# The delta recurrence of layer 2 in pairs of steps, its bases and sums on TensorE, and its coefficients through DRAM

## The chip, the cores and the metric

One Trainium2 chip, all 8 cores. Every core runs the same program; the time is that of the slowest core, in microseconds (us) on the device, from the first to the last instruction and what lies around them. TensorE multiplies matrices, VectorE and ScalarE work on tiles element by element, GpSimd is a slower helper beside VectorE, SyncE issues transfers. Each engine works through its own queue in order; semaphores tie the queues together.

## The reference, cut to what matters

A network of four layers. The change touches the attention of layer 2, a recurrence over 512 steps, for 16 heads of 8 lanes each; q and k have unit length per head:

```python
def step(state, qkv):
    q_t, k_t, v_t = qkv
    v_old = jnp.einsum('bhd,bhde->bhe', k_t, state)
    delta = jnp.clip(v_t - v_old, -CLAMP, CLAMP)
    update = jnp.clip(BETA * k_t[..., :, None] * delta[..., None, :], -CLAMP, CLAMP)
    state = state + update
    m = jnp.max(jnp.abs(state), axis=(-2, -1), keepdims=True)
    state = jnp.where(m > STATE_CAP, state * 0.9, state)
    o = jnp.clip(jnp.einsum('bhij,bhj->bhi', state, q_t), -CLAMP, CLAMP)
```

with BETA 0.9, CLAMP 1 and STATE_CAP 10. Beside it the layer has 8 small experts (128 to 512 to 128, GELU between), whose weighted sum is `g`.

## The kernel before, in words

Lanes (16 heads x 8) lie on the 128 partitions, the 512 steps along the free dimension. Since `v_old` is a sum over earlier steps of (k_s . k_t) x delta_s x BETA, a step needs only the inner products of keys ("gram") and the earlier deltas.

`delta_project` (line 1412) makes k, q and v by TensorE, takes lengths by a product with `same_head`, normalises on VectorE (lines 1484 to 1487) and spreads the key's lanes into `keys` (line 1449). GpSimd prepares `spread` and `gather` (lines 1430, 1432).

`delta_and_experts` (line 1494) walks 32 chunks of 16 steps on VectorE. Of a step: line 1589 clips the remainder `r` to the delta; a filler follows; line 1603, a scan of 2, adds the delta's share to the next step's remainder; line 1610 adds it to the up to 30 later ones of a window of two chunks. The fillers of a chunk are the states of the chunk before (line 1549, eight scans of 16 at line 1554, the maximum at 1556) and the base for the chunk after next (lines 1568, 1573, 1598), 14 in all. GpSimd makes outer products of keys (line 1632), TensorE sums them over lanes (1653) and ScalarE copies them into a ring of 6 `gram` tiles (1692). The experts go behind the grams: up products (1667), GELU (1705), down products (1678), weighting (1715), and GpSimd's sum into `g` (1644). Line 1311 loaded their weights earlier. The stage ends when the highest state (1621 to 1625) tells whether the slow form with shrinking has to run, `delta_with_shrinking`. `delta_output` (line 1815 on) multiplies states by q and sums.

The order on each engine is written out by hand: `chain.mark` signals one more VectorE operation, `dve.wait_ge(dve_done, n)` waits for its n-th. What frames a step:

```python
chain.mark(nc.vector.tensor_scalar(share, k.r[:, t:t + 1], -CLAMP, CLAMP, ALU.max, ALU.min))
clipped = chain.n
if s < len(fillers):
    chain.mark(fillers[s]())
dve.wait_ge(dve_done, clipped)
```

Of the kernel before, what the change touches and what calls it, by code (L numbers as in the profile page):

```python
# [7 lines left out]
F32 = mybir.dt.float32  # L8
# [16 lines left out]
E = 8  # L25
# [1351 lines left out]
WINDOW = 2 * CHUNK  # L1377
RING = 6
PIECES = 2
PER_EXPERT = CHUNKS // E  # L1380
BETA, CLAMP, STATE_CAP, SHRINK = 0.9, 1.0, 10.0, 0.9
NEAR_CAP = 9.99


class DeltaWork:


    def __init__(self, nc, ctx):
# [5 lines left out]
        self.steps = sb("steps", [P, 3, S])  # L1394
        self.delta = self.steps[:, 0, :]
        self.r = self.steps[:, 2, :]
        self.q = sb("q", [P, S])
        self.key = sb("key", [P, S])
        self.keys = sb("keys", [P, DN, S])
        self.states = sb("states", [P, CHUNKS, DN, CHUNK])  # L1400
        self.of_head = sb("of_head", [P, H])
        self.same_head = sb("same_head", [P, P])
        self.spread = sb("spread", [P, DN, P])
# [7 lines left out]

def delta_project(nc, c, k):

    with ExitStack() as ctx:
        st = Stage(nc, ctx, "p2")
        (filled, made, moved, squared, summed, rooted, dve_done, key_ready, spread_made, act_spread,
         dve_spread, negated) = st.sems(
            "filled", "made", "moved", "squared", "summed", "rooted", "dve_done", "key_ready", "spread_made",
            "act_spread", "dve_spread", "negated")
        names = "kqv"  # L1420
# [3 lines left out]
        length = st.sb("length", [P, 2, S])  # L1424
        with nc.Block() as block:
            @block.gpsimd
            def _(pool):

                lane_of = c.ident[:].rearrange("p (h d) -> p d h", d=DN).unsqueeze(3)
                nc.gpsimd.tensor_copy(k.spread[:].rearrange("p d (h e) -> p d h e", e=DN),  # L1430
                                      lane_of.broadcast_to([P, DN, H, DN])).then_inc(filled, 1)
                nc.gpsimd.memset(k.gather[:], 0.0).then_inc(filled, 1)

            @block.tensor
            def _(pe):
# [4 lines left out]
                for i in range(2):  # L1440
                    pe.wait_ge(squared, i + 1)
                    nc.tensor.matmul(c.ps[3 + i][:], k.same_head[:], square[:, i, :], start=True,
                                     stop=True).then_inc(summed, 1)
                pe.wait_ge(filled, 2)
                pe.wait_ge(key_ready, 1)
                pe.wait_ge(moved, 3)
                pe.wait_ge(rooted, 2)
                for d in range(DN):
                    nc.tensor.matmul(c.ps[d][:], k.spread[:, d, :], k.key[:], start=True,
# [3 lines left out]
            def _(act):  # L1453
                act.wait_ge(loaded, 16 * n_loads)
                for i, n in enumerate(names):
# [3 lines left out]
                nc.scalar.activation(k.r, k.v[:], ACT.Copy, scale=-1.0).then_inc(negated, 1)  # L1459
                for i, n in enumerate("kq"):  # L1460
                    nc.scalar.activation(square[:, i, :], raw[n][:], ACT.Square).then_inc(squared, 1)
                for i in range(2):
                    act.wait_ge(summed, i + 1)
                    nc.scalar.activation(length[:, i, :], c.ps[3 + i][:], ACT.Sqrt).then_inc(rooted, 1)
                for d in range(0, DN, 2):
                    act.wait_ge(spread_made, d + 1)
                    nc.scalar.activation(k.keys[:, d, :], c.ps[d][:], ACT.Copy).then_inc(act_spread, 1)

            @block.vector
            def _(dve):  # L1470
# [4 lines left out]
                                                 k.of_head[:].unsqueeze(2).broadcast_to([P, H, DN])))  # L1475
                dve.wait_ge(filled, 2)
# [3 lines left out]
                chain.link(nc.vector.tensor_scalar(diagonal, k.of_head[:].unsqueeze(1).broadcast_to([P, DN, H]), -BETA,  # L1480
                                                   None, ALU.mult))
                for i, (n, to) in enumerate((("k", k.key), ("q", k.q))):
# [3 lines left out]
                    dve.wait_ge(moved, i + 1)  # L1486
                    nc.vector.tensor_tensor(to[:], raw[n][:], length[:, i, :], ALU.mult).then_inc(key_ready, 1)
                for d in range(1, DN, 2):
                    dve.wait_ge(spread_made, d + 1)
                    nc.vector.tensor_copy(k.keys[:, d, :], c.ps[d][:]).then_inc(dve_spread, 1)  # L1490
# [3 lines left out]
def delta_and_experts(nc, c, k):  # L1494
# [9 lines left out]
    with ExitStack() as ctx:  # L1504
        st = Stage(nc, ctx, "d2")
        (outer_ready, gram_made, gram_copied, dve_done, chunk_done, over_found, turned_over, up_done, gelued, down_done,
         scaled, added, marked) = st.sems(
            "outer_ready", "gram_made", "gram_copied", "dve_done", "chunk_done", "over_found", "turned_over", "up_done",
            "gelued", "down_done", "scaled", "added", "marked")
        outer = st.sb("outer", [P, 2, CHUNK, WINDOW])  # L1510
        gram = st.sb("gram", [P, RING, CHUNK, WINDOW])
        minus_beta = st.sb("minus_beta", [P, P])
        change = st.sb("change", [P, DN, CHUNK])
        one = st.sb("one", [P, CHUNK])
        given = st.sb("given", [P, DN, CHUNK])
        base = st.sb("base", [P, CHUNK])
        peak = st.sb("peak", [P, CHUNKS])
# [3 lines left out]
        weighted = st.sb("weighted", [P, 2, QB, D])  # L1521
        gram_banks = (6, 7)
        rows = CHUNK // PIECES

        def steps(t, j, n=CHUNK):
            return t[:, j * CHUNK:j * CHUNK + n]

        def pair(first, step):

            return bass.AP(tensor=k.steps[:].tensor, offset=k.steps[:].offset + first, ap=[[3 * S, P], [step, 2]])  # L1530

        def width(j):
# [1150 lines left out]
```

## Time and profile before

| what | value |
|---|---|
| median of 3 runs | 951.15 us (950.74 to 951.57) |
| the profiled execution | 951.9 us, span of its slowest core 950.1 us |
| spans of the 8 cores | 943.9 to 950.1 us |
| mean granted clock of TensorE | 0.816 to 0.825 of 2.4 GHz |
| busy on that core | TensorE 662.0, VectorE 625.7, ScalarE 338.3, GpSimd 150.4 us |
| recurrence, first to last step | 436.8 to 694.3 us |

A row of a group view reads: line, engine, operation, output <- inputs, sizes (partitions x elements) and count | busy us, mean ns of one | idle before, and who ended it. PE is TensorE, PEld its weight load, DVE VectorE, ACT ScalarE, POOL GpSimd, SPq SyncE's queue. The granted clock is 1.00 at 2.4 GHz and 0.50 at 1.2 GHz.

### The profile page before, as it was taken

How to read it: one execution, taken by the hardware profiler on the slowest of the kernel's cores; microseconds unless marked ns; L12 is line 12 of the kernel's file. 1: busy time of each engine (PE TensorE's matmuls, PEld its weight loads, DVE VectorE, ACT ScalarE, POOL GpSimd, SP SyncE). 2: the span in 40 equal slices, each digit the busy share in tenths (PEclk: the TensorE clock that was granted, in tenths of full speed). 3: DMA queues.
4: the chain of work that ended last, by engine and by line, in shares of the span. 5: the costliest groups of instructions: out<-in, count | busy, mean ns of one | idle time of the engine just before them, and what ended most of it. 6: DMA issues, size and time to landing. Idle time of an engine off the chain costs nothing. (4 is left out here: it accounts for less than half of the span.)

```text
span 950.1 us, 13615 instructions; the slowest of 8 cores (943.9 to 950.1 us)
## 1 busy us (share of the span) xinstructions
PE 662.0 (70%) x3962; PEld 389.6 (41%) x3962; DVE 625.7 (66%) x3098; ACT 338.3 (36%) x787; POOL 150.4 (16%) x229
## 2 busy tenths in 40 slices
PE   1599799999589996257353545365044899995996
PEld 0344346666355665112131323144012556653564
DVE  4866256665446783347999999999963557631643
ACT  2245356554445563124102211122002446663221
POOL 0100024443213331104102201211012100000000
PEclk9999799999785999559666775778566859995999
DMA  4320575000200000320000000000002510000000
GB/s 122 73 65 0 85 140 177 1 2 1 53 1 1 1 2 7 110 69 1 1 1 1 0 1 1 1 0 1 1 6 72 151 50 2 1 1 1 1 1 11
DMA packets 32042, 28.90 MB, mean 30 GB/s; under 512 B 6704, under 2 KB 27600, under 8 KB 31840
## 3 DMA queue, kind: packets, MB, share of 16 engines
q1 hardware_dynamic: 31968, 28.03, 12.2%
q8 instruction: 32, 0.52, 0.2%
q14 instruction: 42, 0.34, 0.1%
HBM read 27.72 MB, written 5.55 MB: 35 GB/s over the span
## 5 line engine op out<-in xcount | busy, mean ns | idle before, releaser
L1610 DVE SCALAR_TENSOR_TENSOR l_steps<-d_gram,l_steps 128x30 f32<-128x30 f32 (+3 forms) x510 | 129.0, 253 | 0.0
L1653 PE MATMUL ps<-d_outer,d_minus_beta 128*128 128x512 f32 (+1 forms) x64 | 52.8, 947 | 105.8 <-ACT d_gram L1692 66.5
L889 POOL TENSOR_SCALAR a_probs<-a_probs,a_rinv 128x512 f32<-128x512 f32 (+3 forms) x128 | 76.6, 612 | 147.5 <-DVE a_rinv L1075 147.5
L1603 DVE TENSOR_TENSOR_SCAN l_steps<-d_gram,l_steps 128x2 f32<-128x2 f32 x511 | 84.1, 165 | 1.8
L1692 ACT ACTIVATE d_gram<-ps 128x512 f32<-128x512 f32 (+1 forms) x32 | 18.9, 591 | 175.6 <-DVE l_steps L1610 168.9
L1589 DVE TENSOR_SCALAR l_steps<-l_steps 128x1 f32<-128x1 f32 x512 | 74.0, 144 | 2.1 <-ACT d_gram L1692 1.9
L1653 PEld LDWEIGHTS ps<-d_outer,d_minus_beta 128*128 128x128 f32 x64 | 15.0, 276 | 139.1 <-issue 88.6
L931 PE MATMUL ps<-a_KT,a_QT 64*128 64x512 f32 (+3 forms) x256 | 69.0, 598 | 2.5 <-ACT a_probs L1002 1.0
L1554 DVE TENSOR_TENSOR_SCAN l_states<-d_one,l_states,d_change 128x16 f32<-128x16 f32 x248 | 69.6, 281 | 0.3
L1062 DVE TENSOR_REDUCE a_top<-ps 128x1 f32<-128x512 f32 x64 | 41.4, 686 | 36.9 <-PE ps L931 36.9
L942 PE MATMUL ps<-ident,a_probs 128*128 128x128 f32 x416 | 62.0, 289 | 4.5 <-ACT a_PT L1015 3.2
L942 PEld LDWEIGHTS ps<-ident,a_probs 128*128 128x128 f32 x416 | 45.6, 144 | 44.0 <-POOL a_probs L889 38.5
L955 PE MATMUL ps<-a_PT,a_V 128*64 128x128 f32 x832 | 61.8, 287 | 0.0
L1002 ACT ACTIVATE a_probs<-ps,a_top 128x512 f32<-128x512 f32 x64 | 43.4, 683 | 41.0 <-DVE a_top L1062 41.0
L2379 ACT ACTIVATE a_PT<-ps 128x512 f32<-128x512 f32 (+1 forms) x96 | 45.4, 527 | 34.8 <-PE ps L2223 22.6
L955 PEld LDWEIGHTS ps<-a_PT,a_V 128*64 128x64 f32 x832 | 45.3, 140 | 11.9 <-issue 11.8
L1002 ACT ACTIVATE a_probs<-a_biased,a_top 128x128 f32<-128x128 f32 (+3 forms) x64 | 35.4, 554 | 34.3 <-DVE a_top L1057 34.2
L1057 DVE CUSTOM_DVE_ANT_0 a_biased<-ps,bias,a_null_s 128x128 f32<-128x128 f32 (+3 forms) x64 | 32.7, 548 | 20.5 <-PE ps L931 20.3
L1632 POOL TENSOR_TENSOR d_outer<-l_key 128x512 f32<-128x512 f32 (+1 forms) x32 | 33.0, 1042 | 58.4 <-PE ps L1653 35.5
L1090 DVE COPY a_PT<-ps 128x512 f32<-128x512 f32 (+3 forms) x64 | 37.1, 580 | 6.8 <-PE ps L942 6.8
L1678 PEld LDWEIGHTS ps<-l_w,d_hT 128*128 128x128 f32 x256 | 38.4, 236 | 7.5 <-issue 5.6
L1678 PE MATMUL ps<-l_w,d_hT 128*128 128x128 f32 x256 | 37.7, 318 | 1.5 <-ACT d_hT L1705 1.5
(391 smaller groups left out, 1345.3 us busy)
## 6 DMA issues: line engine op xcount, KB each, us to landing
copies<-table SPq DMA_DIRECT2D x1, 5120.0 KB, 34.8
bias<-copies SPq DMA_DIRECT2D x4, 1024.0 KB, 12.8
l_w<-in_L_ffn_W_dram SPq DMA_DIRECT2D x16, 256.0 KB, 5.9
bias<-in_all_latents_dram SPq DMA_DIRECT2D x8, 256.0 KB, 5.2
l_wg<-in_L_ffn_wg_dram SPq DMA_DIRECT2D x8, 192.0 KB, 5.1
l_wu<-in_L_ffn_wu_dram SPq DMA_DIRECT2D x8, 192.0 KB, 4.9
l_wd<-in_L_ffn_wd_dram SPq DMA_DIRECT2D x8, 192.0 KB, 5.1
a_wq<-in_L_attn_Wq_dram SPq DMA_DIRECT2D x2, 512.0 KB, 4.4
```

The source lines that it names most:

```text
L889: nc.gpsimd.tensor_scalar(probs[:, n % PROBS, 0:width], probs[:, n % PROBS, 0:width], rinv[:, n:n + 1], 1.0, ALU.mult, ALU.mult).then_inc( ...
L931: nc.tensor.matmul(c.ps[n % S_BANKS][:, 0:a.keys(m) * P], queries, keys, start=True, stop=True).then_inc(scored, 1)
L942: last = nc.tensor.transpose(c.ps[T_BANK + side][:, k * P:(k + 1) * P], probs[:, n % PROBS, k * P:(k + 1) * P], c.ident[:])
L955: last = nc.tensor.matmul(c.ps[O_BANK + group % 2][DH * side:DH * (side + 1), (m % GROUP) * P:(m % GROUP + 1) * P], a.values(w, m, side, k ...
L1002: nc.scalar.activation(probs[:, n % PROBS, 0:width], src, ACT.Exp, bias=top[:, n:n + 1], scale=-1.0 if a.bias is not None else 1.0, accum_ ...
L1554: pieces.append(lambda d=d, start=start: nc.vector.tensor_tensor_scan(k.states[:, j, d, :], one[:], change[:, d, :], start, ALU.mult, ALU. ...
L1589: chain.mark(nc.vector.tensor_scalar(share, k.r[:, t:t + 1], -CLAMP, CLAMP, ALU.max, ALU.min))
L1603: chain.mark(nc.vector.tensor_tensor_scan(pair(S + t + 1, S), row[:, s:s + 2], pair(t, 2 * S + 1), 0.0, ALU.mult, ALU.add))
L1610: last = nc.vector.scalar_tensor_tensor(out=k.r[:, rest], in0=row[:, s + 2:n], scalar=share, in1=k.r[:, rest], op0=ALU.mult, op1=ALU.add)
L1653: nc.tensor.matmul(c.ps[gram_banks[j % 2]][:, 0:CHUNK * width(j)], minus_beta[:], outer[:, j % 2, :, 0:width(j)], start=True, stop=True).t ...
L1678: last = nc.tensor.matmul(c.ps[4 + d % 2][:, q * P:(q + 1) * P], hT[:, d % 2, f, q * P:(q + 1) * P], k.w2[:, d, f, :], start=f == 0, stop= ...
L2379: nc.scalar.activation(PT[:, late % 2, hl, part_at[part]:part_at[part] + widths[part]], c.ps[exp_banks[n % 3]][:, 0:widths[part]], ACT.Exp ...
```

## The change

Steps go in 256 pairs. For each pair, one scan on VectorE runs over three rows of a `terms` line (minus the first delta, the first delta's effect on the second, the second delta): each row sums the terms that the earlier pairs left, adds the base and clips it by `bounds`, through `min(term - state, bound)`. A 2x3 product (`share` to the next pair) and an update of the pairs after it (`later`) write the new terms. The filler stands between scan and product, and the update of pair p - 1 behind the product of pair p. The base no longer comes from VectorE: after each chunk ScalarE copies the deltas out (`kept`), TensorE turns them, adds their outer product to a running state, VectorE masks it (`masked`, at the chunk's third pair), TensorE multiplies it with the keys (`based`), ScalarE copies it into `terms` (`base_copied`, waited for at the chunk's seventh pair). The grams of the first two chunks are made as before, in halves; the others come as products of masked keys (`fill`, 8 a block of 128 steps), are written to DRAM by SyncE, 8 writes a block, and read back, spread over lanes, one load a chunk, into a ring of 4. States are made 64 steps at a time. TensorE sums `g`.

The diff, cut to its core:

```diff
+PAIR = CHUNK // 2
+COUPLES = S // 2
+LAG = 6
+WIDE = PAIR + LAG
+BASE = 2 * (WIDE - 1) + 1
+CUT = BASE + 1
+SLOTS = CUT + 1
+TERM_RING = 64
+RING = 4
+EARLY = 2
+GROUP_STEPS = 64
+def sources(t):
+    return t if t < LAG else LAG + (t - LAG) % PAIR
+        self.terms = sb("terms", [P, LAG + TERM_RING, 3, SLOTS])
+        self.bounds = sb("bounds", [P, LAG + 2 * PAIR, 3, SLOTS])
...
@@ delta_project, gpsimd
+                nc.gpsimd.memset(bounds[:], OPEN).then_inc(cleared, 1)
+                nc.gpsimd.memset(terms[:], 0.0).then_inc(cleared, 1)
+                nc.gpsimd.memset(bounds[:, :, 0, BASE:], CLAMP).then_inc(opened, 1)
+                nc.gpsimd.memset(bounds[:, :, 2, BASE:], CLAMP).then_inc(opened, 1)
+                for t in range(LAG + PAIR):
+                    at = BASE - 2 * sources(t) - 1
+                    for part, value in ((terms, OPEN), (bounds, 0.0)):
+                        rows = part[:, t:t + 1] if t < LAG else part[:, t::PAIR]
+                        nc.gpsimd.memset(rows[:, :, 0:2, at:at + 1], value).then_inc(opened, 1)
@@ delta_project, tensor: behind the lengths
+                nc.tensor.matmul(c.ps[5][:, 0:COUPLES], k.minus_beta[:], product[:], start=True,
+                                 stop=True).then_inc(linked, 1)
+                for q in range(QB):
+                    last = nc.tensor.transpose(c.ps[6][:, q * P:(q + 1) * P], k.key[:, q * P:(q + 1) * P], c.ident[:])
...
@@ delta_and_experts, sync
+                for m in range(EARLY, CHUNKS):
+                    b, i = divmod(m, PER_BLOCK)
+                    if i == 0 or m == EARLY:
+                        sp.wait_ge(gram_copied, fill_number(b, fills))
+                        for w in range(b * PER_BLOCK, (b + 1) * PER_BLOCK):
+                            at = w % PER_BLOCK
+                            sp.dma_start(
+                                bass.AP(tensor=c.grams.tensor, offset=c.grams.offset + w * H * CHUNK * wide,
+                                        ap=[[wide, CHUNK], [CHUNK * wide, H], [1, wide]]),
+                                block_gram[CHUNK * at:CHUNK * (at + 1), :, 3 * PAIR * at:3 * PAIR * at + wide]
+                            ).then_inc(written, 16)
+                        sp.wait_ge(written, 16 * PER_BLOCK * (b + 1))
+                    if m >= RING:
+                        sp.wait_ge(batch_done, m - RING + 1)
+                    sp.dma_start(gram[:, m % RING].rearrange("p s t -> p (s t)"),
+                                 bass.AP(tensor=c.grams.tensor, offset=c.grams.offset + m * H * CHUNK * wide,
+                                         ap=[[CHUNK * wide, H], [0, DN], [1, CHUNK * wide]])
+                                 ).then_inc(gram_loaded[m % RING], 16)
@@ delta_and_experts, vector
+                def share(p, first, n):
...
+                    to = bass.AP(tensor=terms[:].tensor,
+                                 offset=terms[:].offset + term_at(first) * 3 * SLOTS + BASE - 2 * (first - p),
+                                 ap=[[(LAG + TERM_RING) * 3 * SLOTS, P], [1, 2], [3 * SLOTS - 2, n], [SLOTS, 3]])
...
+                    return nc.vector.tensor_tensor(
+                        to, coefs, both(p).unsqueeze(2).unsqueeze(3).broadcast_to([P, 2, n, 3]), ALU.mult)
...
+                        scan_at = chain.n
+                        if i == 2 and m >= 1:
+                            dve.wait_ge(gathered, m)
...
+                            nc.vector.tensor_tensor(gathered_state[:], c.ps[state_bank][:, 0:P], k.same_head[:],
+                                                    ALU.mult).then_inc(masked, 1)
+                        elif group >= 0 and not (i == 0 and m % PER_GROUP == 0):
...
+                                chain.mark(filler(group, n_filler))
...
+                        if p + 1 < COUPLES:
+                            chain.mark(share(p, p + 1, 1))
+                        if p > 0:
+                            parts = later(p - 1)
+                            for part in parts:
...
+                                    chain.mark(share(p - 1, *part))
+                        ready = chain.n
+                        dve.wait_ge(dve_done, ready)
...
+                for d in range(0, DN, 2):
+                    for kind in range(3):
+                        chain.mark(filler(group, 3 * d + kind))
+                        chain.link(filler(group, 3 * (d + 1) + kind))
@@ delta_and_experts, tensor, chunk m
+                        nc.tensor.matmul(c.ps[turn_bank][rows_of(m - 1), 0:P], k.delta[:, two_chunks(m - 1)], c.ident[:],
+                                         start=True, stop=True).then_inc(turned, 1)
+                        for n in downs_of(m - 1):
+                            add_up(n)
...
+                        nc.tensor.matmul(c.ps[state_bank][:, 0:P], k.turned_key[rows, (m - 1) % 2, b * P:(b + 1) * P],
+                                         turned_delta[rows, :], start=m == 1, stop=True).then_inc(gathered, 1)
+                    for x, n in enumerate(downs_of(m)):
...
+                        nc.tensor.matmul(c.ps[base_bank][:, 0:3 * n], gathered_state[:],
+                                         k.key3[:, rows, :].rearrange("p n c -> p (n c)"), start=False,
+                                         stop=True).then_inc(based, 1)
+                    for n in ups_of(m):
...
+                    for b, n in fills_of(m):
+                        fill(b, n)
@@ delta_and_experts, scalar, ahead of the chunks
+                for j in range(H // 4):
+                    nc.scalar.activation(own_key[:, j, :], k.key[:], ACT.Copy, scale=own_head[:, j:j + 1]).then_inc(
+                        masked_keys, 1)
+                    copy_half(j)
+                for n in range(fills):
+                    copy_fill(0, n)
```

`ups_of(m)` gives two up products a chunk to chunk 4, then one; `downs_of(m)` two down products in chunks 3 to 5, then one; `fills_of(m)` two fills in the third to sixth chunk of a block, for the next block.

## Rows read from the trace of the kernel before

**Rows 1.** The page: the span, and VectorE's line of the 40 slices.
```profile
span 950.1 us, 13615 instructions; the slowest of 8 cores (943.9 to 950.1 us)
...
DVE  4866256665446783347999999999963557631643
```

**Rows 2.** Windows view, all engines: stretch, busy (x count), granted clock, DMA share, GB/s.
```profile
436.80:694.30 257.50, 115.46 (x381) 64.54 (x380) 254.51 (x1993) 46.59 (x96) 40.20 (x38) 0.69 0.00 1
662.00:690.00 28.00, 0.00 (x0) 0.00 (x0) 27.59 (x248) 0.00 (x0) 0.00 (x0) 0.50 0.00 1
```

**Rows 3.** Windows view of line 1589 (the clip) alone: one instruction a step.
```profile
436.80:694.30 257.50, 73.95 (x512) 0.69 0.00 1
662.00:690.00 28.00, 8.94 (x63) 0.50 0.00 1
```

**Rows 4.** Tile views of VectorE's operations: count, ns min/median/max, first and last start.
```profile
L1603 DVE TENSOR_TENSOR_SCAN l_steps<-d_gram,l_steps x511: 129/146/1006, 437.0 to 694.0; 128x2 f32<-128x2 f32 x171
...
L1549 DVE TENSOR_TENSOR d_change<-l_keys,l_steps x32: 279/282/1359, 449.0 to 694.4; 128x128 f32<-128x128 f32 x32
...
L1554 DVE TENSOR_TENSOR_SCAN l_states<-d_one,l_states,d_change x248: 229/241/1274, 457.4 to 696.7; 128x16 f32<-128x16 f32 x124
...
L1554 DVE TENSOR_TENSOR_SCAN l_states<-d_one,d_change x8: 173/180/182, 449.5 to 453.3; 128x16 f32<-128x16 f32 x8
...
L1568 DVE TENSOR_TENSOR d_given<-l_keys,l_states x60: 202/211/1000, 454.2 to 685.5; 128x64 f32<-128x64 f32 x60
L1573 DVE TENSOR_REDUCE d_base<-d_given x60: 235/244/256, 455.0 to 686.4; 128x8 f32<-128x64 f32 x60
...
L1556 DVE TENSOR_REDUCE d_peak<-l_states x32: 264/272/286, 453.7 to 697.0; 128x1 f32<-128x128 f32 x32
```

**Rows 5.** Timeline of VectorE: start, us, line; a step, and a stalled filler.
```profile
501.31 0.15 DVE L1589 TENSOR_SCALAR l_steps<-l_steps 128x1 f32<-128x1 f32 x1
501.49 0.16 DVE L1603 TENSOR_TENSOR_SCAN l_steps<-d_gram,l_steps 128x2 f32<-128x2 f32 x1
501.56 0.23 DVE L1610 SCALAR_TENSOR_TENSOR l_steps<-d_gram,l_steps 128x15 f32<-128x15 f32 x1
501.71 0.15 DVE L1589 TENSOR_SCALAR l_steps<-l_steps 128x1 f32<-128x1 f32 x1
...
503.57 1.27 DVE L1554 TENSOR_TENSOR_SCAN l_states<-d_one,l_states,d_change 128x16 f32<-128x16 f32 x1
```

**Rows 6.** Timeline of GpSimd at the same moment.
```profile
503.54 1.26 POOL L1644 TENSOR_TENSOR g<-g,d_weighted 128x512 f32<-128x512 f32 x1 [26.90 <-ACT d_weighted L1715]
```

**Rows 7.** SyncE's queue: issue times by tile view and timeline; then us to landing.
```profile
L1311 SPq DMA_DIRECT2D l_w<-in_L_ffn_W_dram x16: 357/596/2949, 392.9 to 406.5; - x16
...
392.85 3.20 SPq L1311 DMA_DIRECT2D l_w<-in_L_ffn_W_dram  x7
...
392.85 14.39 SPq L1311 DMA_DIRECT2D l_w<-in_L_ffn_W_dram  x16
...
l_w<-in_L_ffn_W_dram SPq DMA_DIRECT2D x16, 256.0 KB, 5.9
...
out_dram<-x SPq DMA_DIRECT2D x1, 256.0 KB, 2.3
```

**Rows 8.** Windows view as above: TensorE idle since 498.3, and busy throughout.
```profile
502.00:506.00 4.00, 0.14 (x1) 0.14 (x1) 4.00 (x21) 3.77 (x9) 2.46 (x3) 0.54 0.00 0
...
554.00:562.00 8.00, 8.00 (x40) 5.77 (x41) 7.93 (x73) 0.60 (x1) 0.00 (x0) 0.82 0.00 1
```

**Rows 9.** Timeline of TensorE at full clock: four up products, four down products.
```profile
644.42 3.60 PE L1667 MATMUL ps<-xnT,l_w 128*128 128x512 f32 x8
...
653.07 3.84 PE L1678 MATMUL ps<-l_w,d_hT 128*128 128x128 f32 x32 [1.47 <-ACT d_hT L1705]
```

**Rows 10.** Groups of ScalarE: a tiny operation, and a copy of 128 columns.
```profile
L1007 ACT ACTIVATE a_null_weight<-a_null_less 128x2 f32<-128x2 f32 x32 | 6.0, 187 | 0.0
...
L1015 ACT ACTIVATE a_PT<-ps 128x128 f32<-128x128 f32 x8 | 2.0, 254 | 0.0
```

**Rows 11.** Timeline of the projection stage: VectorE's copy beside GpSimd's memset.
```profile
409.30 1.66 DVE L1474 COPY l_same_head<-l_of_head 128x128 f32<-128x128 f32 x1
409.93 0.95 POOL L1432 MEMSET l_gather<- 128x1024 f32 x1
```

**Rows 12.** Timeline of VectorE: the last operation of the stage.
```profile
698.31 0.14 DVE L1625 TENSOR_SCALAR l_over<-d_highest 1x1 int32<-1x1 f32 x1
```

More of the change, by code:

```diff
@@ L1409, in __init__, with couples @@
         self.over = sb("over", [1, 1], I32)
+def couples(t):
+    return t.rearrange("p (n two) -> p n two", two=2)
 def delta_project(nc, c, k):
@@ L1491, in delta_project @@
+                chain.wait()
         st.end()
@@ L1520, in delta_and_experts @@
         hT = st.sb("hT", [P, 2, f_tiles, S])
[L1521 to L1532, printed above, removed]
-            return WINDOW if j + 1 < CHUNKS else CHUNK
-        def rounds(e):
-            first = RING + PER_EXPERT * e
-            return range(0, RING) if e < 0 else range(min(first, CHUNKS), min(first + PER_EXPERT, CHUNKS))
@@ new lines, in later, with filler @@
+                def later(p):
+                    first, end = p + 2, min(PAIR * (p // PAIR) + WIDE, COUPLES)
+                    wrap = next((t for t in range(first + 1, end) if term_at(t) < term_at(t - 1)), end)
+                    done = []
+                    if first < end:
+                        done.append((first, wrap - first))
+                    if wrap < end:
+                        done.append((wrap, end - wrap))
+                    return done
+                def filler(group, n):
+                    d, kind = divmod(n, 3)
+                    steps = slice(group * GROUP_STEPS, (group + 1) * GROUP_STEPS)
+                    if kind == 0:
+                        return nc.vector.tensor_tensor(change[:, d % 2, :], k.keys[:, d, steps], k.delta[:, steps], ALU.mult)
+                    if kind == 1:
+                        start = k.states[:, d, group * GROUP_STEPS - 1:group * GROUP_STEPS] if group > 0 else 0.0
+                        return nc.vector.tensor_tensor_scan(k.states[:, d, steps], one[:], change[:, d % 2, :], start,
+                                                            ALU.mult, ALU.add)
+                    at = group * DN + d
+                    return nc.vector.tensor_reduce(peak[:, at:at + 1], k.states[:, d, steps], AX, ALU.max,
+                                                   apply_absolute_value=True)
@@ new lines, in _ @@
+                for u in range(halves):
+                    pe.wait_ge(outer_ready, u + 1)
+                    wait_bank(u)
+                    nc.tensor.matmul(bank_of(u)[:, 0:PAIR * wide], k.minus_beta[:], outer[:, u % 2], start=True,
+                                     stop=True).then_inc(gram_made, 1)
+                pe.wait_ge(masked_keys, 4)
+                for n in range(fills):
+                    fill(0, n)
+                pe.wait_ge(c.delta_in.experts_loaded, 16 * k.n_expert_loads)
```

514 lines of the change are left out of this document (326 added, 188 removed).

## The prediction

> **What bounds the kernel now.** I looked first at the page: the slowest core spans 950.1 us, and VectorE's line of the slices shows a block of nines in its middle [rows 1]. That block is the delta recurrence of layer 2. The windows view over 436.8 to 694.3 us shows VectorE busy for 254.5 of 257.5 us while TensorE is busy for less than half, ScalarE for a fifth, and no transfer runs [rows 2]. So 27% of the span hangs on VectorE's queue alone. The same stretch asked for line 1589 alone gives 512 steps, 0.503 us each; the later stretch in which GpSimd does nothing [rows 2] gives 28.0 / 63 = 0.444 us [rows 3]. The timeline shows why: in one step a clip, a scan of 2, and an update of up to 30 follow each other, 0.40 us from clip to clip, a filler adding little [rows 5]; but a scan of 16 that starts at 503.57 lasts 1.27 us instead of its median 0.241 [rows 4, 5], just while GpSimd runs `g<-g,d_weighted` for 1.26 us [rows 6]. GpSimd has 38 operations in this stretch, 40.2 us [rows 2]; 257.5 - 512 x 0.444 = 30 us is what they hold VectorE up. The rest, 227 us, is steps.
>
> **Costs of VectorE's kinds.** Medians without such a stall [rows 4]: a product of 64 takes 0.211, of 128 0.282, so 0.141 fixed and 1.10 ns an element. The maximum of 128 takes 0.272, so of 64 0.206 by the same slope. A scan of 16 with a constant start takes 0.180: (180 - 141) / 16 = 2.43 ns an element; a start read from memory makes it 0.241. From the starts in the timeline: an operation that waits for nothing starts 0.08 us before its forerunner's end, one that waits for it 0.035 after [rows 5].
>
> The scan's slope is the largest unknown. Its ends are 1.10 (a product's) and 2.43 (fixed start, 16 elements); the new scan has a constant start, so I take 2.43. The Trainium skill, "DVE: opcode table, instruction layouts, handler registers and perf-mode slots", section 6. Datapath and trigger behaviour, says the built-in scan runs at half throughput, which at a product's slope would be 2.1 to 2.2. By that the sum below would be some 6 us lower.
>
> **The new recurrence, per pair of steps.** 256 pairs take the place of 512 steps. From pair 6 on, a scan covers 61 + 2 x sources elements, with sources 6 to 13: 73 to 87, mean 80, so 0.180 + 64 x 2.43 ns = 0.336. The next in the queue is a filler: product 0.211, scan of 64 0.241 + 48 x 2.43 ns = 0.358, or maximum 0.206, mean 0.258, overlapping at both ends, so the product behind it starts 0.258 - 0.16 = 0.10 after the scan's end (0.035 without filler, about 0.13 with the 128-wide mask product out of PSUM); mean 0.096. The 2x3 product: its follower starts 0.071 after it. Then the update of later pairs, 2 x n x 3 elements, n = 12 to 5, mean 51: 0.141 + 51 x 1.10 ns = 0.197. Its output steps 29 words per element. The nearest row is the reduction that reads 64 elements across a stride: 0.244 against 0.206 for a contiguous one [rows 4], 0.6 ns an element more, so 0.228. The next scan waits for it: 0.035. Sum: 0.336 + 0.096 + 0.071 + 0.228 + 0.035 = 0.766 a pair, 6.13 us a chunk of 8 pairs. Two steps of before at 0.503 are 1.006. Both bases and states leave this queue for TensorE or wider fillers.
>
> **What else is on the path, in time order.**
>
> Projection stage. GpSimd gets memsets of 1914 and 6090 elements and 30 small ones. 1024 took 0.95, and VectorE's copy beside it took 1.66 us, until the memset ended [rows 11]. The big ones last 6.6 us, until about 418, where the key's normalisation could start 2 us earlier than before thanks to the new order but stands 1 to 2 behind it; the small ones hide under it. TensorE gets one 256-column product and four transposes, VectorE nine small operations, some 2.5 us, mostly in TensorE's and ScalarE's shadow. I take +1.5 (ends -1, +5).
>
> Start of the recurrence stage. The first scan waits for two half grams and two masked keys, about as before: 436.8 + 1.5. Chunks 0 and 1 then last some 11 us. But chunk 2 takes its gram from DRAM: ScalarE's four keys (0.6) and four halves (0.45) end at 438.9 + 1.5 = 440.4; eight fills, 420 columns each, at TensorE's full clock: 8 x 0.9 x 420/512 = 5.9 (an up product of 512 takes 3.60 / 4 = 0.9 [rows 9]), last copy 0.5: 446.8. SyncE then issues eight writes of 256 runs of 168 bytes: I take 0.75 each, between the median 0.596 and the mean 0.9 (14.4 / 16) of the expert loads: 6.0; ends 0.36 and 2.95, that row's extremes [rows 7]. Landing took 2.3 for the output and 5.9 for loads of 256 KB [rows 7]: 4.0 for these. Then one load of 344 KB, 0.6 + 3.6. Chunk 2 starts at 461, where VectorE alone would be there at about 450. This **11 us wait** is part of the change.
>
> Chunks 2 and 3 have no fillers: 16 x 0.71 = 11.4. Chunks 4 to 31: 224 x 0.766 = 171.6. Twelve updates split at the ring's end, 12 x 0.12 = 1.4.
>
> Block switches at chunks 8, 16, 24. SyncE's queue is in order: the writes of a block wait for its last fill (end of the chunk three before), the block's first load waits for them: 6.0 + 4.0 + 4.2 = 14.2 against two chunks, 12.3. So 2 each, 6 in all. Behind them later loads are early.
>
> The base loop, once a chunk: scan 7 ends, two ScalarE copies (0.187 for 2 elements [rows 10]), transpose, copy (0.254), product, mask on VectorE at pair 2, downs, base, copy, needed at pair 6. At the full clock the state is there after about 1.7 us, VectorE asks at 0.42 + 2 x 0.77 + 0.26 = 2.2; the base is there at 3.5, after a down of 3.84 / 4 = 0.96 [rows 9], asked at 5. It hides. At half the clock it is 2.6, a stall of 0.4. TensorE was at 0.54 soon after idling four microseconds and came to 0.82 in a stretch where it was busy throughout [rows 8]; the new gaps are 1 to 2 us, so I take mostly the full clock, and 8 us for both this and the crowded chunks 3 to 5.
>
> Tail. The states of the last 64 steps: 12 couples of fillers, (2 x 0.211 - 0.045) + (2 x 0.358 - 0.045) + (2 x 0.206 - 0.045) = 1.42, four times: 5.7; kept 0.45, maximum 0.2, g's addition 0.7, turned maximum 0.45: 7.5. Before, 694.3 to 698.5 [rows 12], 4.2.
>
> **Sum.** 461 + 11.4 + 171.6 + 1.4 + 6 + 8 + 7.5 = 666.9 against 698.5: -31.6. The profiled execution took 951.9, so 920.3; the median shown, 951.15, lies 0.75 below it, so 919.6. I say **920**.
>
> Costed at nothing: 39 GpSimd operations go and 4 come (their stalls are in the 0.503); g's sum on TensorE, 32 x 0.24, and ScalarE's work, some 3 to 4 us a chunk, lie under VectorE's 6.13, and become visible only if VectorE's chunk falls below 5. The output stage has the same operations over contiguous states.
>
> **Rivals.**
> 1. *Half the clock paces the loop.* For it: TensorE is at 0.69 in the stretch [rows 2]. Chunks without fills would stall 0.4 (20 of them: 8); in the 12 with fills TensorE has 8.8 us of work at the half clock against 6.13, 2.7 late, say half of the time: 16. With 24 for 8: **936**. Wholly at half: 44 for 8, 956, not likely, as being busy throughout raised it.
> 2. *Strided output costs more.* If a write across a stride costs 1.46 ns an element instead of 0.6 (more than twice the read's), 51 x 0.86 = 44 ns on 240 pairs: **930**. The Trainium skill, "Vector Engine (DVE) Microarchitecture Reference", section 5.2 Measured stream behaviour on trn2, has a port at full rate only for runs of two adjacent words, and 2.5 ns a column for small steps on the output alone; by it the update would take 0.27. The reduction [rows 4] agrees in direction, at 0.6.
> 3. *Slower than before: SyncE's writes.* They are first in SyncE's queue before four block loads, and VectorE waits for those. If each issue lasts as the slowest expert load, 2.95 [rows 7], a round costs 17.6 more, four 70: **990**. It decides from 31.6 / 4 = 7.9 a round, an issue of 1.75 us. For it: 256 short runs in 16 partitions; against: the nine issues after the first seven, most of 512 runs, took (14.39 - 3.20) / 9 = 1.24 each, waits for the queue included [rows 7].
> 4. *Writes and loads are quick.* A round of 8 instead of 14 gives 6 back at the start and all 6 at the switches: **908**.
>
> **Chances.** Forecast 0.45 (own range 908 to 932), rival 1 0.15, rival 2 0.15, rival 4 0.13, rival 3 0.12. Range 896 to 950: the scan at its middle slope and quick transfers at the low end, rival 1 at its worse half at the high end; outside lie rival 3 and a scan at 1.1 ns (0.106 less a scan, 27 us). A measurement of this kernel tells about 0.2% from no change. Faster by more: all but rival 3 and the worst of rival 1, 0.86; within it 0.02; slower 0.12.
>
> **What would show it.** The new scan at 0.31 to 0.34 and the update at 0.2 to 0.27; a pair every 0.77; no VectorE operation of about 1 us; a hole of VectorE of some 11 us before the third chunk, released by a transfer, and three of about 2; a tail of 7.5; TensorE's clock near full. Wrong it would be if VectorE waits each chunk for `gathered` or the base, or if the holes are over 8 us each.

## The result, and the profile after

The changed kernel takes 972.8 us (median of 4, 969.9 to 974.1) against 951.4: **2.2% slower**, ratio 1.022 with an interval of 1.020 to 1.025. The forecast was 920, between 896 and 950. Some of the executions told of below fell on a chip state that slows one die; the times given for single executions are of undisturbed ones.

The page after, the rows that answer to [rows 1], and its row of TensorE's granted clock by slice:

```profile
span 968.1 us, 13880 instructions; the slowest of 8 cores (955.4 to 968.1 us)
...
DVE  4866266664446774395559568568873557631643
...
PEclk9999799999776997576677567676557859995999
```

VectorE's block of nines is gone. The windows view of the recurrence, from its first scan to its last (columns as in [rows 2]):

```profile
438.90:708.40 269.50, 223.74 (x824) 153.21 (x822) 182.46 (x976) 76.86 (x256) 0.09 (x1) 0.66 0.19 44
```

Against [rows 2] VectorE's work fell from 254.5 to 182.5 us, as meant. The stretch still grew from 257.5 to 269.5: VectorE is idle for 87 us of it, and TensorE went from 115 to 224 us of busy time. The view of waits over the layer says on whom VectorE waits (who waits, for what, us in total, times, longest):

```profile
DVE d_gathered_state L1791 <- PE ps L1900: 51.7, 22, 5.7
...
DVE d_results L1723 <- DMA d_gram<-grams: 8.1, 2, 5.2
...
DVE d_change L1754 <- ACT l_delta L1970: 7.2, 4, 2.3
...
DVE d_results L1723 <- ACT l_terms L1995: 6.7, 8, 1.9
```

Most of it, 51.7 us, is the wait at the third pair of a chunk for the state that TensorE makes; transfers account for 8.1. Where it falls is seen when the starts of that mask product (line 1791, one a chunk) are set one behind the other. The table has, from the timelines of this and of the later kernels, the us from one to the next; a star marks an interval in which TensorE does two fills. Chunks 15 to 18, 23 and 25 to 27 are left out.

```
chunk            after   e1     e2     e3     e4     e6
 3               11.54*  5.86   7.95*  7.92*  6.91*  7.58*
 4               11.22*  5.91   7.97*  9.37*  6.68*  6.87*
 5               11.10*  6.02   7.98*  9.60*  6.68*  6.88*
 6               12.39*  6.16   7.97*  7.10*  6.17*  6.19
 7               6.15    6.76   6.36   6.80   5.98   5.97
 8               6.63    6.17   8.90   8.47   11.12  7.37
 9               6.37    6.76   6.68   7.10   7.09   8.36*
10               6.24    7.01   6.41   7.01   7.01   6.93*
11               11.97*  6.21   7.98*  10.00* 8.71*  6.11*
12               10.12*  5.99   7.97*  10.00* 6.44*  6.11*
13               10.19*  6.75   7.98*  10.00* 6.21*  6.64
14               10.21*  6.11   7.98*  10.00* 6.07*  6.10
19               8.04*   6.46   7.98*  10.01* 8.72*  8.82*
20               10.22*  7.01   7.98*  10.00* 8.71*  6.73*
21               10.23*  7.43   7.98*  10.00* 8.71*  6.30
22               10.23*  6.21   7.97*  10.00* 8.72*  6.11
24               11.17   7.01   9.07   7.57   13.90  6.05
28 to 31, mean   6.99    6.72   6.44   6.70   6.99   6.23
```

The 12 starred intervals of the changed kernel sum to 127.5 us; at the 6.13 of the forecast they would be 73.6. They are longer by **53.9**, the other 16 from chunk 7 on (without 24) by 7.7 together, and chunk 24 by 5 for a transfer. The timeline of TensorE and ScalarE through one of the long ones (start, us, engine, line):

```profile
605.89 0.63 PE L1891 MATMUL ps<-ident,l_delta 128*32 128x128 f32 x2 [0.82 <-ACT l_delta L1970]
...
606.45 0.80 PE L1883 MATMUL ps<-d_weighted,ident 128*128 128x128 f32 x2
...
607.04 0.64 PE L1897 MATMUL ps<-d_gathered_state,ident 128*128 128x128 f32 x2
...
607.60 0.79 PE L1900 MATMUL ps<-d_turned_delta,l_turned_key 32*128 32x128 f32 x2
...
608.33 2.08 PE L1908 MATMUL ps<-l_w,d_hT 128*128 128x128 f32 x8
608.43 0.29 DVE L1791 TENSOR_TENSOR d_gathered_state<-ps,l_same_head 128x128 f32<-128x128 f32 x1 [1.89 <-PE ps L1900]
...
610.91 1.89 PE L1927 MATMUL ps<-xnT,l_w 128*128 128x512 f32 x2
...
612.73 0.97 PE L1862 MATMUL ps<-l_key,d_own_key 32*128 32x210 f32 x4
...
613.74 0.52 ACT L1953 ACTIVATE d_block_gram<-ps 128x420 f32<-128x420 f32 x1 [2.17 <-PE ps L1862]
614.31 0.65 PEld L1862 LDWEIGHTS ps<-l_key,d_own_key 32*128 32x128 f32 x4 [0.94 <-ACT d_block_gram L1953]
...
615.32 0.52 ACT L1953 ACTIVATE d_block_gram<-ps 128x420 f32<-128x420 f32 x1 [1.06 <-PE ps L1862]
615.74 0.32 ACT L1970 ACTIVATE l_delta<-d_results 128x8 f32<-128x8 f32 x2
616.08 0.23 DVE L1754 TENSOR_TENSOR d_change<-l_keys,l_delta 128x64 f32<-128x64 f32 x1 [2.22 <-ACT l_delta L1970]
```

This is a closed cycle of 10.2 us. TensorE turns the deltas, sums, makes the state, a down product, the base, an up product and a fill; the second fill waits for ScalarE's copy of the first, as both use one bank; ScalarE copies the second before it comes, in its queue, to the new deltas; and TensorE cannot turn those before. VectorE had ended the chunk's last scan at 613.9; its deltas are handed on at 616.06. The windows of one us from the same stretch (columns as in [rows 2]) show the clock through it, here a piece from each half:

```profile
603.00:604.00 1.00, 0.48 (x3) 0.15 (x1) 0.93 (x7) 0.48 (x1) 0.00 (x0) 1.00 0.00 0
...
609.00:610.00 1.00, 1.00 (x7) 1.00 (x7) 0.95 (x5) 0.00 (x0) 0.00 (x0) 0.50 0.00 0
```

TensorE does its long products at 0.50 and has 1.00 back when it comes to the fills and their gaps. Over the whole interval the granted clock is 0.67. In the interval of 11.97 that ends at chunk 11 it was 0.50 throughout, and the same work kept TensorE busy for 10.54 us:

```profile
531.79:543.76 11.97, 10.54 (x31) 6.99 (x31) 5.84 (x33) 2.88 (x9) 0.00 (x0) 0.50 0.18 57
```

### The profile page after: what moved, and what is told of

Read it like the earlier page. It is cut to its first block and busy times, and to the rows that moved or that the text cites. A ratio compares the mean times of both kernels' runs of the same rounds, so it can differ in the third digit from the quotient of the medians.

```text
span 968.1 us, 13880 instructions; the slowest of 8 cores (955.4 to 968.1 us)
## 1 busy us (share of the span) xinstructions
PE 773.3 (80%) x4412; PEld 480.8 (50%) x4412; DVE 569.3 (59%) x2114; ACT 371.1 (38%) x953; POOL 118.4 (12%) x225
## 5 line engine op out<-in xcount | busy, mean ns | idle before, releaser
L1723 DVE TENSOR_TENSOR_SCAN d_results<-l_terms,l_bounds 128x81 f32<-128x81 f32 (+9 forms) x256 | 83.0, 324 | 28.9 <-DMA d_gram<-grams 8.1
L1735 DVE TENSOR_TENSOR l_terms<-d_gram,d_results 128x6 f32<-128x6 f32 (+8 forms) x521 | 81.3, 201 | 1.9
L1908 PE MATMUL ps<-l_w,d_hT 128*128 128x128 f32 x256 | 59.7, 410 | 0.0
L1908 PEld LDWEIGHTS ps<-l_w,d_hT 128*128 128x128 f32 x256 | 51.9, 302 | 5.8 <-issue 4.7
L1927 PE MATMUL ps<-xnT,l_w 128*128 128x512 f32 x64 | 52.0, 925 | 1.1 <-ACT d_block_gram L1953 0.8
L1995 ACT ACTIVATE l_terms<-ps 128x24 f32<-128x24 f32 (+1 forms) x31 | 6.6, 213 | 96.8 <-PE ps L1920 96.8
L1891 PE MATMUL ps<-ident,l_delta 128*32 128x128 f32 x62 | 16.9, 367 | 30.4 <-ACT l_delta L1970 30.2
L1791 DVE TENSOR_TENSOR d_gathered_state<-ps,l_same_head 128x128 f32<-128x128 f32 x31 | 8.8, 285 | 51.8 <-PE ps L1900 51.7
L2106 POOL TENSOR_TENSOR o_part<-l_states,l_q 128x512 f32<-128x512 f32 x2 | 2.9, 1486 | 278.5 <-issue 278.5
L353 PE MATMUL ps<-ident,xn 128*128 128x128 f32 x16 | 5.3, 434 | 39.4 <-ACT xn L373 39.4
```

Source lines behind the costliest of these rows:

```text
L1723: return nc.vector.tensor_tensor_scan(line(results, p % (2 * PAIR)), line(terms, term_at(p)), line(bounds, bound_at(p)), 0.0, ALU.subtract ...
L1735: return nc.vector.tensor_tensor(to, coefs, both(p).unsqueeze(2).unsqueeze(3).broadcast_to([P, 2, n, 3]), ALU.mult)
L1908: last = nc.tensor.matmul(c.ps[down_bank][:, x * P:(x + 1) * P], hT[:, e % 2, f, q * P:(q + 1) * P], k.w2[:, e, f, :], start=f == 0, stop= ...
L1927: nc.tensor.matmul(c.ps[n % 2][:], k.w1[:, e, f * P:(f + 1) * P], c.xnT[:, 0, :], start=True, stop=True).then_inc(up_done, 1)
```

## The experiments

Theory A: in the chunks with fills, that cycle through TensorE and ScalarE sets the pace. Theory B: VectorE's queue or the transfers do. Theory C: the hand-overs alone.

**e1_no_later_fills** leaves out the fills and writes of blocks 1 to 3; its later chunks use block 0's grams.

```diff
-            return [(b + 1, n) for n in (2 * (i - 2), 2 * (i - 2) + 1)] if b + 1 < blocks and 2 <= i <= 5 else []
+            return [(b + 1, n) for n in (2 * (i - 2), 2 * (i - 2) + 1)] if False else []
...
-                    if i == 0 or m == EARLY:
+                    if m == EARLY:
...
-                                 bass.AP(tensor=c.grams.tensor, offset=c.grams.offset + m * H * CHUNK * wide,
+                                 bass.AP(tensor=c.grams.tensor, offset=c.grams.offset + m % PER_BLOCK * H * CHUNK * wide,
```

> Leaves out the fills of blocks 1 to 3 and their writes; chunks 8 to 31 read the grams of block 0 again, so TensorE loses 24 of its 32 fills. Theory A (in the chunks with fills, one cycle of TensorE and ScalarE sets the pace: turn, sums, downs, base, up, fill, copy, fill, copy, next deltas): the 12 long chunks (11.6 us for the first four, 10.2 for the others against 6.2) vanish, all chunks lie between 6.2 and 7.1, the recurrence takes 269 - 53 = 216 us and the kernel 918 to 925. Theory B (transfers through DRAM or VectorE's own longer queue pace it): at most 8 us less, 965 or more.

917.4 us in one execution, where theory A had 918 to 925. All chunks from the third on take 5.9 to 7.4 (column e1). 24 fills with their writes cost 55 us. The run takes out writes together with fills, so it does not part the two by itself; the waits above do, with 8.1 us for transfers against 51.7 for TensorE's state. VectorE's own queue, as long as before, did not pace: theory B falls.

**e2_no_experts** leaves out the experts' products, GELUs, weighting and the sum into g, and keeps the fills.

```diff
         def ups_of(m):
...
-            return range(min(first, ups), min(last, ups))
+            return range(0)
...
         def downs_of(m):
...
-            return range(2 * (m - 3), 2 * (m - 2)) if m < 6 else range(m, m + 1)
+            return range(0)
```

> Leaves out the experts' products, their GELUs, weighting and sum; the fills stay. Theory A: the cycle in a chunk with fills loses a down product (1.85 us at half clock), an up product (1.8) and a sum (0.57), so 10.2 falls to about 6.2 even with the granted clock near 0.5 throughout; kernel 915 to 925. A rival C (the hand-overs between the fills and ScalarE's copies alone make the long chunks, whatever else TensorE does): chunks with fills stay at 8 or more, kernel 945 or more.

941.0 us in one execution: between the two. The long chunks fall from 10.2 to 7.97, not to the 6.2 that I expected of theory A. TensorE has 6.55 us of work in each instead of 8.8, and does all of it at the lower clock, where the changed kernel had 0.67. The windows view over four of them:

```profile
523.90:555.80 31.90, 26.18 (x73) 17.81 (x73) 23.27 (x125) 7.84 (x28) 0.00 (x0) 0.50 0.13 36
```

At a clock of 0.50 two fills, the copy between them, the copy behind them and the chain of the state still stand one behind the other. So both halves count: the experts' work in the cycle (2.2 us, measured across the two clocks) and the serial fills (1.8 beyond 6.2). Chunks 8, 16 and 24 took 8.9 to 9.4: with the experts gone, the read back from DRAM shows.

**e3_two_banks** gives the second fill of a chunk the free columns of the base's bank.

```diff
+BESIDE = 64
...
+                    if number >= fill_number(1, 0) and number % 2:
+                        return c.ps[base_bank][:, BESIDE:]
...
-                        pe.wait_ge(gram_copied, number)
+                        pe.wait_ge(gram_copied, number - 1)
...
+                        if fills_of(m - 1):
+                            pe.wait_ge(gram_copied, fill_number(*fills_of(m - 1)[-1]) + 1)
...
                     for b, n in fills_of(m):
+                        if n % 2:
+                            pe.wait_ge(base_copied, m)
                         fill(b, n)
...
```

> The second fill of a chunk goes to a bank of its own, so it no longer waits for ScalarE's copy of the first. Theory A: the wait of 0.61 us in each of 12 chunks goes, and with it some of TensorE's idle time: 7 to 10 us less, 962 to 966. If the short idle time is what lets the granted clock fall in those chunks, they fall from 10.2 to 8 or less and the kernel to 945 or less. If VectorE or the transfers paced: no change.

958.4 and 954.9 us in two executions, 14 to 18 less than the changed kernel and more than the 7 to 10 expected. One reason was not foreseen: the second fill does not only lose its wait, it runs beside the first. Each fill uses 32 rows of the array for itself. One fill in the changed kernel, and both fills of a chunk in e3, each at a granted clock of 0.50:

```profile
464.61 1.76 PE L1862 MATMUL ps<-l_key,d_own_key 32*128 32x210 f32 x4
...
607.16 1.78 PE L1865 MATMUL ps<-l_key,d_own_key 32*128 32x210 f32 x8
```

Column e3 shows where the time came from: the first block's long chunks fell to 7.1 to 9.6, the later ones stand at 10.00, where the changed kernel mostly had 10.2. The windows view over a long interval of the changed kernel, and over those of e3's second block:

```profile
608.43:618.65 10.22, 8.79 (x31) 5.96 (x31) 5.70 (x28) 2.88 (x9) 0.00 (x0) 0.67 0.11 34
...
524.00:564.00 40.00, 35.12 (x121) 23.46 (x121) 23.31 (x124) 11.09 (x36) 0.00 (x0) 0.50 0.10 26
```

TensorE idles a little less, 1.2 us a chunk instead of 1.4, and its clock lies *lower*, 0.50 instead of 0.67 ([rows 8] had 0.82 for a stretch busy throughout). What the parallel fills save, the lower clock takes back. Less idle time did not bring the clock up.

**e4_fill_copies_behind** adds that ScalarE copies a chunk's fills behind the next chunk's deltas.

```diff
                                              ACT.Copy).then_inc(tcopied, 1)
+                        for b, n in fills_of(m - 1):
+                            copy_fill(b, n)
...
-                    for b, n in fills_of(m):
-                        copy_fill(b, n)
```

> As e3_two_banks, and ScalarE copies a chunk's fills only after it has handed on the next chunk's deltas (kept, tcopied). Theory A: beside the 0.61 us the copies (0.52 and more) leave the cycle: 1.2 to 1.7 us in each of 12 chunks, 14 to 20 us less, 953 to 959; and if TensorE then idles so little that its granted clock stays at 1.00, the long chunks fall to 6.2 to 7 us and the kernel to 925 to 935. Rival D (TensorE's work alone, 8.5 us at half clock, paces): chunks stay at 8.5 or more, about 950.

942.4 and 936.9 us in two executions, between what theory A and rival D had. Of the 12 long chunks seven now take 6.1 to 6.9 and five 8.7: the clock stays up in one part of them and not in the other. The price appears at the block switches, 11.1, 14.3 (chunk 16) and 13.9: the last copies of a block come later, the chunks before are shorter, and VectorE waits for the read back from DRAM:

```profile
DVE d_results L1724 <- DMA d_gram<-grams: 26.4, 4, 8.1
```

**e5_sums_ahead** is the changed kernel with the running state's product (always) and g's sum (where no fill precedes) ahead of TensorE's wait for the deltas.

```diff
+                        spare = not fills_of(m - 1)
+                        if spare:
+                            for n in downs_of(m - 1):
+                                add_up(n)
+                        if m >= 2:
+                            pe.wait_ge(masked, m - 1)
+                            nc.tensor.matmul(c.ps[state_bank][:, 0:P], c.ident[:], gathered_state[:], start=True, stop=False)
                         pe.wait_ge(kept, m)
...
```

> The changed kernel with two products moved on TensorE's queue: the running state's (always) and g's sum (where no fill precedes) now stand ahead of the wait for the new deltas. Theory A (two kinds of chunk: without fills the chain deltas, turn, sums, state paces by 0.7 us where the granted clock is 0.50; with fills TensorE's and ScalarE's whole cycle does): the waits of 0.7 at the mask in some 12 chunks without fills go, those with fills stay above 9.5; 6 to 9 us less, 963 to 967. If the cycle with fills were a matter of that chain too, they would shorten by 0.7 as well and the kernel come to about 956.

963.8 us (957.5 to 967.0), ratio 1.011 with 1.006 to 1.015. The last four chunks fell from 6.99 to 6.23 on average and no longer wait; of the twelve long ones eleven stay at 9.5 to 11.7 and one took 7.72. So in a chunk without fills it is the order ahead of the state that costs 0.7 at half clock, in one with fills it is not.

**e6_relieved** joins e4 and e5 and makes a block's fills one or two chunks earlier.

```diff
-            return [(b + 1, n) for n in (2 * (i - 2), 2 * (i - 2) + 1)] if b + 1 < blocks and 2 <= i <= 5 else []
+            i -= b == 0
+            return [(b + 1, n) for n in (2 * i, 2 * i + 1)] if b + 1 < blocks and 0 <= i <= 3 else []
```

> e4_fill_copies_behind (937 to 942, its block switches waited 5, 8 and 8 us for transfers, its later chunks without fills 0.7 for the state) with the reordering of e5_sums_ahead and the fills of a block one or two chunks earlier. Theory A: 8 us from the chunks without fills, some 15 from the block switches, the chunks with fills still at 8 or more wherever the clock is at 0.50: 914 to 922, faster than both kernels. If the transfers were not what the switches waited for: 928 or more.

920.2 us (914.5 to 925.8), as expected, ratio to the kernel before **0.967** with 0.963 to 0.971: faster than both. Its two windows hold a natural experiment, two intervals with fills at the high clock and one at the low, the same instructions:

```profile
519.10:531.32 12.22, 10.50 (x61) 6.99 (x61) 11.35 (x61) 5.70 (x21) 0.00 (x0) 0.94 0.19 56
568.60:577.42 8.82, 8.82 (x31) 5.75 (x30) 5.80 (x33) 2.58 (x10) 0.00 (x0) 0.50 0.28 78
```

At 0.94 an interval takes 6.11, VectorE is busy for 93% and sets the pace. At 0.50 TensorE is busy for all of 8.82 and sets it.

**e7_sum_on_gpsimd** is e6 with g's sum given back to GpSimd.

```diff
+                for n in range(downs):
+                    pool.wait_ge(scaled, n + 1)
+                    if n >= QB:
+                        pool.wait_ge(added, n - QB + 1)
+                    nc.gpsimd.tensor_tensor(c.g[:, n % QB, :], c.g[:, n % QB, :], weighted[:, n % 2, :],
+                                            ALU.add).then_inc(added, 1)
```

> e6_relieved with g's sum given back to GpSimd, 32 additions of 128 columns. TensorE's cycle loses 0.57 us (half clock) in the chunks with fills, some 12 x 0.5 = 6 us; VectorE is held up by up to 0.35 a chunk, at most 11 us, less where it waits anyway. Theory A with GpSimd's interference: between 4 less and 6 more than e6_relieved. Without the interference: 4 to 6 less.

924.4 us, ratio 0.971 with 0.967 to 0.975: not told from e6's. GpSimd's additions last 0.48 on average, and the tile view has VectorE's longest scan at 0.500 and longest product at 0.516, where e6 has 0.341 and 0.291:

```profile
L1737 DVE TENSOR_TENSOR l_terms<-d_gram,d_results x521: 138/204/516, 440.2 to 662.9; 128x6 f32<-128x6 f32 x94, 128x42 f32<-128x42 f32 x12, 128x36 f32<-128x36 f32 x12, 128x72 f32<-128x72 f32 x11
L1725 DVE TENSOR_TENSOR_SCAN d_results<-l_terms,l_bounds x256: 284/328/500, 439.9 to 663.1; 128x73 f32<-128x73 f32 x32, 128x77 f32<-128x77 f32 x31, 128x81 f32<-128x81 f32 x31, 128x85 f32<-128x85 f32 x31
```

That agrees with the 1.27 us scan of [rows 5]: where one of VectorE's scans or products lasts over 0.4 us here, it lies beside an addition of GpSimd and ends 0.03 to 0.20 us behind it. What moving the sum to TensorE gained and cost can't be told apart.

**e8_filler_behind** is e6 with the filler behind the 2x3 product.

```diff
-                        elif group >= 0 and not (i == 0 and m % PER_GROUP == 0):
...
                         if p + 1 < COUPLES:
                             chain.mark(share(p, p + 1, 1))
+                        if not (i == 2 and m >= 1) and group >= 0 and not (i == 0 and m % PER_GROUP == 0):
...
                         if p > 0:
                             parts = later(p - 1)
```

> e6_relieved with the filler behind the 2x3 product instead of between scan and product. VectorE's pair then costs 0.28 instead of 0.17 between scan and update, 0.11 more in 168 pairs with fillers, 18 us if VectorE paced everywhere. Theory A (12 chunks are paced by TensorE, 16 with fillers by VectorE): 8 to 14 us more than e6_relieved.

934.2 us, ratio 0.981 with 0.977 to 0.984: 14 more than e6, at the top of what was expected. The filler's place between scan and product is worth 14 of the 18 us that 0.11 in each of 168 pairs would make.

**e9_three_direct** is e6 with EARLY = 3.

```diff
-EARLY = 2
+EARLY = 3
...
                     copy_half(j)
+                for u in range(H // 4, halves):
+                    copy_half(u)
```

> e6_relieved with the grams of three chunks instead of two made directly (EARLY = 3: two more half grams, some 1.2 us more ahead of the block's fills), so that the first gram read from DRAM is needed a chunk, 6 us, later. If the wait of 8.5 us before the third chunk is the round trip through DRAM (writes issued 3.8, landed and read back by 461.2): it shrinks to 3 to 4, 4 to 6 us less than e6_relieved, 913 to 917. If TensorE's and ScalarE's own start work sets it: no gain or 1 us worse.

916.5 us (its lowest 912.6), ratio 0.964 with 0.961 to 0.967; e6's interval is 0.963 to 0.971, so the median lies 3.8 lower but the two are not told apart. VectorE no longer waits for any transfer; its longest idle times at the start are 3.58 and 3.00 for the state, where e6 waited 6.05 for the state and then 8.49 for the gram.

**e10_e4_and_sums_ahead** is e6's other neighbour, e4 with the diff of e5 and without the earlier fills. Against e4:

```diff
+                        spare = not fills_of(m - 1)
+                        if spare:
+                            for n in downs_of(m - 1):
+                                add_up(n)
...
                         pe.wait_ge(kept, m)
...
-                        for n in downs_of(m - 1):
-                            add_up(n)
+                        if not spare:
+                            for n in downs_of(m - 1):
+                                add_up(n)
```

> e4_fill_copies_behind with the two sums ahead of the deltas, but the fills of a block where they were; e6_relieved has them one or two chunks earlier. Separates the two parts of e6_relieved. Theory A: 6 to 9 us off the 937 to 942 of e4_fill_copies_behind, 929 to 935, with waits of 5 to 8 us for transfers left at the block switches. If it comes to 922 or less, the earlier fills did nothing.

928.7 us, at the low edge of what was expected, ratio 0.976 with 0.973 to 0.978, and its waits for transfers at 28.1 us, 9.1 the longest. So the earlier fills are worth some 8 of the way from e4 to e6 and the order of the sums some 8 to 14.

## Why the prediction was wrong

**VectorE's side was right, and it is what e6 reaches.** The shortest chunks take 6.15 to 6.24 in the changed kernel and from 5.97 on in e6 (forecast 6.13), the tail from 708.4 to 715.8 is 7.4 (forecast 7.5), and no operation of the recurrence is stalled any more. The mean over sizes hides two errors that offset each other. By size:

```profile
L1723 DVE TENSOR_TENSOR_SCAN d_results<-l_terms,l_bounds 128x87 f32<-128x87 f32 x31 | 10.5, 340 | 1.1
...
L1723 DVE TENSOR_TENSOR_SCAN d_results<-l_terms,l_bounds 128x73 f32<-128x73 f32 x32 | 10.0, 312 | 8.8 <-ACT l_terms L1995 6.7
...
L1735 DVE TENSOR_TENSOR l_terms<-d_gram,d_results 128x72 f32<-128x72 f32 x28 | 7.8, 280 | 0.0
...
L1735 DVE TENSOR_TENSOR l_terms<-d_gram,d_results 128x24 f32<-128x24 f32 x4 | 0.8, 196 | 0.0
```

The scan's slope is (340 - 312) / 14 = 2.0 ns an element, not 2.43: 0.326 at 80 instead of 0.336. The Trainium skill, "DVE: opcode table, instruction layouts, handler registers and perf-mode slots", section 6. Datapath and trigger behaviour, has the scan at half throughput; by that rule, the trace about agrees, with 2.0 against a product's 1.10. The update's slope is (280 - 196) / 48 = 1.75, not 1.70 with a smaller start: 0.243 at 51 elements instead of 0.228. Rival 2's 1.46 ns for a strided write is not there; 0.65 above a product's 1.10 is, and the update, at 0.243, stays below the 0.27 worked out for small steps. The maximum of 64 elements is 0.202 by the product's slope, not 0.206, which changes nothing in the sum.

**The step that failed is the base loop**, "I take mostly the full clock, and 8 us for both this and the crowded chunks 3 to 5". It cost 62 where the sum had 8: 53.9 in the chunks with fills and 7.7 in the others. The stage ended at 715.8, 49 us behind the 666.9 of the sum: 54 more for this term, 3 less at the third chunk's start, and some 2 less in smaller ones. Two things in it were wrong.

First, the clock. I argued from [rows 8] that being busy throughout raises it. The changed kernel is at 0.66 with TensorE busy for 224 of 269.5 us, e3 at 0.50 with 35.1 of 40, e6 at 0.50 with 8.82 of 8.82. A busy row does not tell the clock here. The Trainium skill, "TensorE: Matmul & The Clock Gate", section What's actually happening, says that the default is throttled and activity releases it; these three rows show TensorE busy and its clock released in part or not at all. Rival 1 named the half clock and had the chunks with fills late half of the time; all twelve were, by 1.9 to 6.3 us. Its price of 8.8 meets e6's 8.82 by luck: e6 does its two fills side by side, and the changed kernel, which does them in turn, was busy for 10.54 in the interval that lay wholly at 0.50. Its worst case does not add up either: 20 x 0.4 and 12 x 2.7 make 40 and not 44, so 952 instead of 956.

Second, what the rival did not have: I counted TensorE's work, not the queue that it shares with ScalarE. One bank for two fills and the copies ahead of the deltas in ScalarE's order close a cycle of 10.2 in which TensorE idles for 1.4, and the one bank makes it do the fills one behind the other. e4 removes both, and its long chunks at half clock take 8.71, with TensorE busy throughout. The sentence "ScalarE's work, some 3 to 4 us a chunk, lie under VectorE's 6.13" was right as a sum and wrong as a place: what counts is what waits behind a copy, and not how long ScalarE works.

**The transfers** (rival 3, rival 4). Eight writes were issued in 3.82 us, 0.48 each, not 0.75, and the first block read back at 458.4, forecast 461; the hole before the third chunk was only 2.9, as VectorE had already waited 5.2 in the second chunk for its state:

```profile
445.80 3.82 SPq L1699 DMA_DIRECT2D grams<-d_block_gram  x8
454.63 4.96 SPq L1707 DMA_DIRECT2D d_gram<-grams  x4
```

Of the three block switches one waited, 5.2; long chunks hid the others, and e4 uncovered them. **The projection stage** was mis-sized: VectorE's copy stood 8.4 us behind GpSimd's memsets, and with it `same_head`, the lengths and the key:

```profile
408.14 8.40 DVE L1549 COPY l_same_head<-l_of_head 128x128 f32<-128x128 f32 x1
```

I had seen this for the 1.66 us copy [rows 11] and placed the wait at the key's normalisation, not at what TensorE's first product needs. The first scan came at 438.9, 2.1 later in a program whose stage began 1.1 earlier: 3.2 instead of 1.5.

**What stays open.** What makes the granted clock rise or fall within a chunk was not settled: the new products differ in several ways from those of before, and none was varied alone. With the same kinds of product, e9's cores stand at 0.84 to 0.85 over their spans and the changed kernel's at 0.80 to 0.81; whether short cycles keep the clock up or the clock keeps them short is not shown. Nor was it varied alone what lets two fills run side by side, the bank or the wait that goes with it.

## What to carry to other kernels

Work moved from the engine that paces to an idle one is free only while its longest cycle, with every hand-over and at the lower clock, is shorter than the pacing engine's; here 6.1 us had to hold 8.0 to 12.4 in 12 of 32 chunks. Price each kind of iteration by itself, follow the queue of the helper engine from its last input to the next one that it must release, and put copies that nobody waits for behind those that somebody does: two banks, a changed order on ScalarE and on TensorE, and earlier fills turned 2.2% slower into 3.3% faster without removing an operation. A bank of its own for each of two short products can do more than save a wait: it let them run side by side.

## What the runs showed of the hardware that was not expected

- TensorE at a granted clock of 0.50 while busy for 8.82 of 8.82 us (e6) and for 35.1 of 40 (e3), with work that ran at 0.94 in another part of the same execution.
- Two fills, each of four products on 32 rows of the array, in two banks last 1.78 us together at a granted clock of 0.50 (e3), and one alone lasts 1.76.
- A VectorE copy of 128 columns that lasts 8.4 us, until the end of GpSimd's memsets of 1914 and 6090 elements (1.69 and 5.17 us), and lasted 1.66 beside one of 1024.
- Writes of 256 runs of 168 bytes from 16 partitions are issued in 0.48 us each, faster than I drew from the expert loads (0.60 median).
